# Conditioned attention on one core: mask added by TensorE, z and z2 turned by VectorE blocks and transfers

## What was changed

The mask becomes a product: GpSimd computes (mask - 1) x 1e6 once for all sequences, splits it into three fp32r terms and writes them to DRAM; a transfer brings the three rows of a group to four partition groups; TensorE adds ones times these rows to each score bank. VectorE's addition falls away, and the mask tensor's loads with it. z from the ninth sequence on and z2 up to the 28th are turned without TensorE: VectorE transposes 32x32 blocks in one instruction, and 16 transfers of 32 partitions by 512 bytes move the blocks to their partitions. z2 is written over y. The first eight z and the last four z2 are still turned by TensorE. Some small tiles move into other buffers.

```diff
+            def load_mask_parts(g):
+                if g == 1:
+                    sp.wait_ge(mask_put, 16)
+                else:
+                    sp.wait_ge(score_done, KT * (g - 1))
+                for h in range(HPT):
+                    sp.dma_start(mask_parts[g % 2][HD * h:HD * h + 3, :].bitcast(F32),
+                                 mask_dram[:, GB * g:GB * (g + 1), :].rearrange("i b n -> i (b n)")).then_inc(mask_in[g % 2], 16)
...
+            def move_z(m):
+                sp.wait_ge(z_blocked, m - ZD + 1)
+                if m > ZD:
+                    sp.wait_ge(zT_done, m)
+                for a in range(GB):
+                    for c in range(HPT):
+                        sp.dma_start(z_turns[HD * c:HD * (c + 1), a, :, :].rearrange("p k n -> p (k n)"),
+                                     z_blocks[HD * a:HD * (a + 1), c, :, :].rearrange("p k n -> p (k n)")).then_inc(z_moved, 16)
+
+            def move_z2(n):
+                sp.wait_ge(z2_blocked, n + 1)
+                if n > 0:
+                    sp.wait_ge(u_done, n)
+                for a in range(GB):
+                    for c in range(HPT):
+                        sp.dma_start(z2_turns[HD * c:HD * (c + 1), a, :, :].rearrange("p k n -> p (k n)"),
+                                     z2_blocks[HD * a:HD * (a + 1), c, :, :].rearrange("p k n -> p (k n)")).then_inc(z2_moved, 16)
...
                 if s - 6 >= 0:
                     store(s - 6)
+                if 0 <= s - 4 < SEQS - GB:
+                    move_z2(s - 4)
+                if ZD <= s + 6 < SEQS:
+                    move_z(s + 6)
...
-                        last = mm(score[h][:, cols], q_T[rows, cols], k_T[rows, cols], start=True, stop=True,
-                                  tile_position=(HD * h, 0))
+                        mm(score[h][:, cols], q_T[rows, cols], k_T[rows, cols], start=(b == 0), stop=False,
+                           tile_position=(HD * h, 0), skip_group_check=True)
...
+                for h in range(HPT):
+                    rows = slice(HD * h, HD * h + 3)
+                    last = mm(score[h][:, :], ones[rows, :], mask_parts[g % 2][rows, :], start=False, stop=True,
+                              tile_position=(HD * h, 0), skip_group_check=True)
...
-                if within(s - 5):
-                    pe.wait_ge(y_done, s)
-                    turn_z2(s - 5, bank_y)
...
-                if within(s + 5):
+                if s + 5 < ZD:
                     keep_z(s + 5, bank_t)
+                elif within(s + 5):
+                    keep_moved_z(s + 5)
...
+            def block_z(m):
+                ve.wait_ge(z_done, m + 1)
+                if m > ZD:
+                    ve.wait_ge(z_moved, 256 * (m - ZD))
+                V.transpose(z_blocks[:, :, :, :].rearrange("p c k n -> p k c n"), z[:, m % GB, :].rearrange("p (k c n) -> p k c n", k=KT, c=HPT)).then_inc(z_blocked, 1)
...
-                V.tensor_tensor(score[h][:, :], score[h][:, :], mask_row[g % 2][:, :, :].rearrange("p b n -> p (b n)"),
-                                ALU.add).then_inc(mask_added, 1)
-                ve.wait_ge(mask_added, HPT * s + h + 1)
...
+            def modulate_moved(n):
+                ve.wait_ge(z2_moved, 256 * (n + 1))
+                for k in range(KT):
+                    last = V.tensor_scalar(u_half[part(n)][:, k * P:(k + 1) * P].rearrange("p (a n) -> p a n", a=GB), z2_turns[:, :, k, :], mod_tab[:, k, n:n + 1],
+                                           mod_tab[:, KT + k, n:n + 1], ALU.mult, ALU.add)
+                last.then_inc(u_done, 1)
...
-                    split_z(s + 5, bank_t)
+                elif within(s + 5):
+                    split_moved_z(s + 5)
...
                 if within(s - 5):
-                    modulate(s - 5, bank_y)
+                    modulate_moved(s - 5)
                 if within(s - 6):
                     add_out(s - 6, bank_a)
                 if within(s - 4):
                     normalise_y(s - 4)
+                if 0 <= s - 4 < SEQS - GB:
+                    block_z2(s - 4)
                 if within(s + 6):
                     normalise_z(s + 6)
+                if ZD <= s + 6 < SEQS:
+                    block_z(s + 6)
```

More of the change, by code:

```diff
@@ L68, in cond_attention @@
         ident_mod = sb("ident_mod", [P, HD])
-        rep_rows = sb("rep_rows", [P, P])
         minus_half = sb("minus_half", [P, GB])
@@ L72, in cond_attention @@
         C_NW, C_NB, C_QB, C_KB, C_SW, C_SB, C_EB, C_MASK = 0, 4, 8, 12, 16, 20, 24, 32
-        norm_b_rep = sb("norm_b_rep", [P, KT, HD])
         q_bias = sb("q_bias", [P, KT])
@@ L84, in cond_attention @@
         z = sb("z", [P, GB, D])
+        z_blocks = sb("z_blocks", [P, HPT, KT, HD])
+        z_turns = sb("z_turns", [P, HPT, KT, HD])
         zT_hi = [sb(f"zT_hi{i}", [P, KT, GT], F32R) for i in (0, 1)]
@@ L88, in cond_attention @@
         y = [sb(f"y{i}", [P, GB, D]) for i in (0, 1)]
-        mask_row = [sb(f"mask_row{i}", [P, GB, P]) for i in (0, 1)]
+        mask_parts = [sb(f"mask_parts{i}", [P, GT], F32R) for i in (0, 1)]
+        mask_dram = nc.dram_tensor("mask_parts_dram", [3, SEQS, P], F32)
+        ones = sb("ones", [P, P], F32R)
         stats1 = sb("stats1", [P, GB, 6])
@@ L109, in cond_attention @@
         late = sb("late", [P, ET, D])
-        z2 = late[:, 0:GB, :]
+        z2_blocks, z2_turns = (late[:, i, :].rearrange("p (c k n) -> p c k n", c=HPT, k=KT) for i in (0, 1))
         u_half = [late[:, GB + 2 * i, :] for i in (0, 1)] + [v[0][:, i, :] for i in (0, 1)]
@@ L120, in cond_attention @@
         vec_rows = yT[0:64, 0:P]
+        norm_b_rep = yT[:, 3 * P:4 * P].rearrange("p (k j) -> p k j", j=HD)
+        rep_rows = probs[2][:, 0:P]
+        mask_terms = probs[0][:, 0:2 * P].rearrange("p (i n) -> p i n", n=P)
+        mask_split = probs[1][:, 0:3 * P].bitcast(F32R).rearrange("p (i n) -> p i n", n=P)
         cond_half = yT[:, P:P + ET * SEQS].rearrange("p (k s) -> p k s", s=SEQS)
@@ L125, in cond_attention @@
         bank_a, bank_b, bank_t, bank_y = pb("bank_a"), pb("bank_b"), pb("bank_t"), pb("bank_y")
+        ZD = 8
         z_banks = [bank_t, bank_y, score[2], score[3]]
@@ L144, in cond_attention @@
         stat1_done, aggr1_done, var1_done, rstd1_done, z_done = (sem(n) for n in ("stat1_done", "aggr1_done", "var1_done", "rstd1_done", "z_done"))
+        z_blocked, z_moved = sem("z_blocked"), sem("z_moved")
         z_turned, zhi_done, zT_done = sem("z_turned"), sem("zhi_done"), sem("zT_done")
@@ L147, in cond_attention @@
         v_done, v_added, v_masked = sem("v_done"), sem("v_added"), sem("v_masked")
-        mask_row_done = sem("mask_row_done")
-        score_done, mask_added, max_done, exp_done = (sem(n) for n in ("score_done", "mask_added", "max_done", "exp_done"))
+        mask_step, mask_put, mask_first = sem("mask_step"), sem("mask_put"), sem("mask_first")
+        score_done, max_done, exp_done = (sem(n) for n in ("score_done", "max_done", "exp_done"))
         probs_turned, probsT_done, av_done, yT_kept, y_turned, rsum_done, y_done = (sem(n) for n in ("probs_turned", "probsT_done", "av_done", "yT_kept", "y_turned", "rsum_done", "y_done"))
         stat2_done, aggr2_done, var2_done, rstd2_done, z2_done = (sem(n) for n in ("stat2_done", "aggr2_done", "var2_done", "rstd2_done", "z2_done"))
+        z2_blocked, z2_moved = sem("z2_blocked"), sem("z2_moved")
         z2_turned, u_done, tanh_done, act_done, hhi_done, h_split = (sem(n) for n in ("z2_turned", "u_done", "tanh_done", "act_done", "hhi_done", "h_split"))
@@ L172, in load_x @@
             def load_x(m):
-                if m >= GB:
+                if GB <= m < GB + ZD:
                     sp.wait_ge(z_turned, m - GB + 1)
+                elif m >= GB + ZD:
+                    sp.wait_ge(z_blocked, m - GB - ZD + 1)
                 sp.dma_start(z[:, m % GB, :], x[m]).then_inc(x_in[m % GB], 16)
[L177 to L180, removed]
+            def load_mask_parts(g):
[6 more added lines that the diff above has]
+                                 mask_dram[:, GB * g:GB * (g + 1), :].rearrange("i b n -> i (b n)")).then_inc(mask_in[g % 2], 16)
             def load_w(n):
@@ L196, in store @@
                 sp.dma_start(out[n], res[:, n % GB, :]).then_inc(stored[n % GB], 16)
+            def move_z(m):
[14 more added lines that the diff above has]
+                                     z2_blocks[HD * a:HD * (a + 1), c, :, :].rearrange("p k n -> p (k n)")).then_inc(z2_moved, 16)
             for m in range(GB):
                 load_x(m)
-            load_mask_row(0)
             sp.dma_start(v_bias[:, :], v_b.partition_broadcast(P)).then_inc(rows_in, 16)
@@ L208, in _ @@
             load_w("o")
-            load_mask_row(1)
             sp.wait_ge(w_split, 3)
@@ L225, in _ @@
                     load_x(s + 9)
-                if s % KT == 1 and 2 <= s // KT + 1 < G:
-                    load_mask_row(s // KT + 1)
+                if s % KT == 1 and s // KT + 1 < G:
```

(83 more changed lines are left out.)

## The computation

```python
xn = layer_norm(x, norm_w, norm_b)
q = (xn @ q_w + q_b).reshape(Bx, Tx, H, -1)
k = (xn @ k_w + k_b).reshape(Bx, Tx, H, -1)
att = jnp.einsum('bnhl,bmhl->bnmh', q, k)
att = att + (1.0 - mask) * -1000000.0
att = jax.nn.softmax(att, axis=2)
v = ((xn @ v_w + v_b) * src_mask[:, :, None]).reshape(Bx, Tx, H, -1)
y = jnp.einsum('bnmh,bmhl->bnhl', att, v).reshape(Bx, Tx, Dx)
e = jax.nn.silu(emb) @ emb_w + emb_b
scale, shift = jnp.split(e[:, None, :], 2, axis=2)
h = layer_norm(y, sb_norm_w, sb_norm_b) * (1.0 + scale) + shift
h = jax.nn.silu(h) @ out_w + out_b
return x + h
```

## The kernel as it stood

| | us |
|---|---|
| median of 3 runs | 590.4 |
| the profiled execution | 590.55 |
| its span in the profile | 588.7 |
| TensorE matmul busy (PE) | 554.9 (94%) |
| VectorE busy (DVE) | 474.6 (81%) |
| ScalarE busy (ACT) | 347.3 (59%) |
| GpSimd busy (POOL) | 153.9 (26%) |
| PE busy between 200 and 320 us | 120.0 of 120 |
| scores plus mask row, VectorE, 128x512, 128 times | 0.691 each |
| maximum of a score bank, VectorE, 128 times | 0.692 each |
| transposed probabilities kept, VectorE, 128x512 | 0.690 each |
| split of turned z, VectorE, 128x512 | 0.690 each |
| copy of turned z, ScalarE, 128x512 | 0.597 each |
| exponential of 128x128, ScalarE, 512 times | 0.377 each |
| a step, output stores at 315.71 and 332.37 us | 16.7 |

### One profiled run, no edit

The page is one execution under the profiler, slowest core; times in us unless marked ns, Lnnn a source line. Parts: engine busy times, 40 slices in busy tenths (PEclk is TensorE's granted clock), DMA queues, the critical chain, the costliest instruction groups (busy, mean ns, idle before and its releaser), DMA issues.

```text
span 588.7 us, 12223 instructions
## 1 busy us (share of the span) xinstructions
PE 554.9 (94%) x4579; PEld 438.2 (74%) x4579; DVE 474.6 (81%) x1048; ACT 347.3 (59%) x1301; POOL 153.9 (26%) x147
## 2 busy tenths in 40 slices
PE   2998989899999999999999999999999999998676
PEld 2676766678787887887888887888877887887454
DVE  5676788888888888988888888988888877888694
ACT  2716576666566656766565656765665656677521
POOL 1031101113333321333333222323333212312235
PEclk9999999999999999999999999999999999999999
DMA  8740321010110211121111211121111100011113
GB/s 245 270 157 19 134 75 62 19 37 19 55 55 20 73 55 55 45 65 55 55 34 41 72 55 56 37 72 55 38 37 55 37 24 33 19 55 37 54 37 107
DMA packets 19867, 37.13 MB, mean 63 GB/s; under 512 B 2049, under 2 KB 2113, under 8 KB 19809
## 3 DMA queue, kind: packets, MB, share of 16 engines
q1 hardware_dynamic: 19696, 36.31, 18.8%
q10 hardware_dynamic: 112, 0.03, 0.0%
HBM read 27.95 MB, written 8.39 MB: 62 GB/s over the span
## 4 chain that ended last, share of the span: by engine, by line
PE 91%; DVE 3%; ACT 3%; DMA 1%; POOL 1%; issue 1%; ACTq 0%
PE bank_b L245 30%; PE bank_a L245 29%; PE bank_t L311 10%; PE score L303 6%; PE bank_y L322 5%; PE bank_t L282 3%; PE bank_y L329 2%; PE bank_y L282 2%; DMA yT<-in_mask_BxS_ff_dram 1%; ACT probs L506 1%; PE bank_a L382 1%; PE bank_t L245 1%; POOL res L620 1%; POOL zT_lo L624 1%; PE bank_y L245 0%
## 5 line engine op out<-in xcount | busy, mean ns | idle before, releaser
L506 ACT ACTIVATE probs<-score,neg_max 128x128 f32<-128x128 f32 x512 | 180.0, 377 | 8.5 <-DVE neg_max L709 8.5
L506 ACT ACTIVATION_READ_ACCUMULATOR probs<-score,neg_max 128x1 f32 x512 | 111.6, 218 | 0.0
L607 POOL TENSOR_TENSOR rstd<-var,minus_half 128x1 f32<-128x1 f32 (+1 forms) x37 | 24.7, 667 | 260.6 <-DVE var L682 207.2
L709 DVE TENSOR_REDUCE neg_max<-score 128x4 f32<-128x512 f32 x128 | 88.5, 692 | 4.4
L706 DVE TENSOR_TENSOR score<-score,mask_row 128x512 f32<-128x512 f32 x128 | 88.5, 691 | 2.0 <-PE score L303 2.0
L311 PE MATMUL bank_t<-ident,probs 128*128 128x128 f32 x512 | 79.1, 277 | 8.7 <-ACT probs L506 6.6
L311 PEld LDWEIGHTS bank_t<-ident,probs 128*128 128x128 f32 x512 | 60.1, 140 | 28.4 <-DVE probsT L714 10.4
L612 POOL TENSOR_TENSOR v<-v,mask_tab 128x512 f32<-128x512 f32 x32 | 42.1, 1315 | 124.4 <-DVE v L698 124.4
L714 DVE COPY probsT<-bank_t 128x512 f32<-128x512 f32 x64 | 44.2, 690 | 28.7 <-PE bank_t L311 28.7
L524 ACT ACTIVATE hT_hi<-late 128x512 fp32r<-128x512 f32 x30 | 19.0, 632 | 76.2 <-DVE late L753 76.2
L512 ACT ACTIVATE probsT<-bank_t 128x512 f32<-128x512 f32 x64 | 37.9, 593 | 35.6 <-PE bank_t L311 35.6
(11 more groups left out here) (151 smaller groups left out, 1147.5 us busy)
## 6 DMA issues: line engine op xcount, KB each, us to landing
z<-in_x_dram SPq DMA_DIRECT2D x32, 256.0 KB, 2.7
res<-in_x_dram SPq DMA_DIRECT2D x32, 256.0 KB, 2.9
out_dram<-res SPq DMA_DIRECT2D x32, 256.0 KB, 2.0
late<-in_L_cond_emb_w_dram SPq DMA_DIRECT2D x2, 2048.0 KB, 7.7
mask_row<-in_mask_BxS_ff_dram SPq DMA_DIRECT2D x8, 256.0 KB, 3.8
y<-in_L_cond_q_w_dram SPq DMA_DIRECT2D x4, 256.0 KB, 7.9
v<-in_L_cond_k_w_dram SPq DMA_DIRECT2D x4, 256.0 KB, 6.9
late<-in_L_cond_v_w_dram SPq DMA_DIRECT2D x4, 256.0 KB, 7.5
```

What stands on the lines that cost most here:

```text
L506: last = act_fn(probs[h][:, cols], score[h][:, cols], ACT.Exp, bias=neg_max[:, s % 2, c:c + 1], accum_out=exp_sum[:, s % 2, c:c + 1])
L709: V.tensor_reduce(neg_max[:, s % 2, h * GB:(h + 1) * GB], score[h][:, :].rearrange("p (b n) -> p b n", b=GB), axis=AX_X, op=ALU.max, negat ...
```

## Expected

The prediction took a closed loop of copies to bound the kernel: 11.3 + 2.0 + 9 = 22.3 us against 16.7, about 123 us over some 22 steps. 590 + 120 = 710 us, 8 times in 10 between 665 and 765.

## On the chip

Slower: a run takes 57.6% more time than it did.

The changed kernel takes 930.64 us, the median of 4 runs (928.45 to 935.86); the kernel before, timed with it, takes 591.02 us. The ratio is 1.576, 95% interval 1.569 to 1.584. The profiled execution has a span of 934.0 us, against 588.7 us.

The account below looks back on a forecast made before the run.

Parts of the forecast that it names:

- Where the loss would arise: In each step's loop of z2 and z copies, ScalarE and VectorE wait for moved z: 22.3 us against 16.7 before.
- The work between landing and the next copies: From z's landing, ScalarE's copy through normalisation and block transpose adds about 9 us before the next copies may start.
- The last landing: In each step's copy loop, the last of 32 copies lands some 2.0 us later.
- The price of an issue: On the one queue issuing z2 and z copies, one starts every 0.34 us; 32 take 11 to 11.5 us a step.
- The mask: Four mask products of 512 columns per step on TensorE should overlap, adding 0.3 us a step, 10 us in all.
- The transposes taken off TensorE: On TensorE, 24 transpose batches for z and 28 for z2 go, 0.44 us each, 23 us.
- The other side: Copies within SBUF issue under about 0.15 us each, z arrives in time, TensorE bounds: about 577 us; faster by over 0.5%: 0.08.

## Review

### Why the prediction was wrong

The main cause first. The time went from 591 to 931 us because a step's 32 copies for z2 and z, issued one after the other on one queue every 0.64 us, stand in a closed loop: the issues (20.4 us), the last landing (1.3 us) and the work that follows it in program order on ScalarE and VectorE before the next block transposes (9.1 us) make 30.8 us, where TensorE needed 16.65 us a step. With the same bytes in 8 copies a step instead of 32, blocks left on their own partitions, the kernel took 577.6 us.

- **Where the loss would arise.** The prediction put it into this loop, from z2's first copy to the next, through ScalarE's wait ahead of the exponentials and VectorE's ahead of the division. Right: the 24 waits for moved z sum to 322.6 us on ScalarE. With the mask product and only z2 moved the kernel took 596.6 us, with the mask product and only z moved 719.0 us; with both moved and z's copies issued ahead of z2's it took 819.3 us.
- **The work between landing and the next copies.** Put at 9 us, measured 9.1 us. The last landing was put at 2.0 us and took 1.3 us from the end of the last issue.
- **The price of an issue: the step that failed.** It was put at 0.34 to 0.36 us, from two small loads at the kernel's start that read DRAM and were issued by ScalarE's queue; 32 of them were 11.3 us. It is 0.64 us, and 32 are 20.4 us. The term was short by 9.1 us a step. Over about 22 steps that is 200 us, and it takes the predicted 710 us to 910 us. Two things make up the gap. The 0.34 us were misread: they lie between an 8-row load and the 32-row load behind it, so they are not the price of 32 rows. SyncE's queue, which issues the copies, started loads of 32 and 128 rows from DRAM every 0.47 to 0.48 us in the trace of the kernel before, and 32 of these would be 15.2 us. The rest goes with the source: with copies of the same rows from DRAM instead of SBUF, on the same queue, the issues came every 0.46 to 0.53 us, 15.9 us for 32, and the kernel took 807.5 us. Why a copy within SBUF holds the queue longer stays open.
- **The account of the measured loss.** 20 steps of 31.34 us instead of 16.65 us make 294 us, two more such steps 29 us, two steps with z's copies alone, at about 21.4 us, 9 us: 332 of 340 us. The mean step is 0.5 us above the turn read in full, in which z2's 16 issues took 10.3 us; they took 10.0 to 11.4 us from step to step, as in 14 of 22 bursts one issue was held 1.0 to 1.9 us. After each idle stretch TensorE's products ran at 1.2 GHz (granted clock 0.77 between 320 and 440 us), which held VectorE for at most 0.9 us in that turn.
- **The mask.** Adding the mask by four products on TensorE was put at 0.3 us a step; with the mask product alone the step grew by 0.26 us and the kernel took 598.6 us. Right.
- **The transposes taken off TensorE.** Put at 0.44 us a batch; two batches gave 0.88 us a step once the copies were few. Right in size, and worthless while the loop sets the step.
- **The other side.** 577 us was named for the case that copies are issued so cheaply, under 0.15 us each, that z arrives in time. They cost 0.64 us. The kernel with 8 copies a step instead of 32, in which z does arrive in time, took 577.6 us, so the sum for a full TensorE was right.

### What to carry to other kernels

Count the transfers that a change adds to each step and take the price of one issue from a transfer of the same kind: same source and destination memory, same queue, like rows, and with another transfer behind it, as one that stands alone or last does not show its price. Then follow the loop, not the sum: 448 copies that had 15 us of room cost nothing in the steady part, and the same copies in front of a transfer that is waited for cost 214 us. Freed time on an engine that does not bound, here 87 us of VectorE with the mask product alone, buys nothing. Whether a second engine's queue could take half of the issues at the same time was not run.

### What the runs showed of the hardware

- The queue's price for a copy within SBUF does not grow from 16 KB (32 partitions) to 64 KB (128 partitions): 0.63 to 0.64 us and 0.60 to 0.62 us a copy, landing 1.8 and 1.9 us after the issue. The Trainium skill, page "DMA: Bandwidth & Descriptors", section "Bandwidth", calls transfers under 64 KB descriptor-dominated, beside a table of loads issued by GpSimd. For these copies, issued by SyncE, neither the issue nor the landing grew with four times the rows.
- The same 16 KB from DRAM took 0.46 to 0.53 us a copy on the same queue, and loads of 3 rows from DRAM 0.32 us.
- How long an issue holds the queue also goes with the transfer in front of it: a load of 256 KB of x from DRAM held SyncE's queue 0.33 us after an idle stretch, 0.36 us behind a 3-row load, 0.43 us behind another load of x, and 0.58 us behind copies within SBUF.
- A block transpose of 128x512 fp32 with strided output took 0.71 us on VectorE, hardly more than the 0.69 us of an addition.
